# A masked attention kernel with two query halves per phase in place of all queries at once

**Trace summary.** One profiled execution on the slowest core, in us unless ns is written; L12 is line 12 of the kernel. 1 busy time (PEld: TensorE's weight loads), 2 busy tenths in 40 slices (PEclk: granted clock), 3 DMA queues, 4 the chain that ended last, 5 costly groups with the idle time before them and its releaser, 6 DMA issues.

```text
span 895.0 us, 15038 instructions
## 1 busy us (share of the span) xinstructions
PE 850.3 (95%) x5320; PEld 430.6 (48%) x5320; DVE 734.4 (82%) x1776; ACT 599.3 (67%) x970; POOL 744.1 (83%) x269
## 2 busy tenths in 40 slices
PE   6789999999999999999999999999999999999884
PEld 2344454454554545455545545545454555555332
DVE  2888788789888988889788898789888897898686
ACT  4666767658776577857776587765778577753551
POOL 2247799997999889997999979998899979999503
PEclk9899999999999999999999999999999999999998
DMA  4210012100230004100141002200041001200021
GB/s 158 83 36 26 12 29 89 48 25 25 71 101 29 13 25 141 48 25 1 27 140 48 25 24 73 98 32 13 25 142 48 26 1 48 71 1 1 1 95 48
DMA packets 39833, 44.09 MB, mean 49 GB/s; under 512 B 1744, under 2 KB 35664, under 8 KB 39760
## 3 DMA queue, kind: packets, MB, share of 16 engines
q1 hardware_dynamic: 39760, 43.13, 15.0%
HBM read 34.73 MB, written 8.39 MB: 48 GB/s over the span
## 4 chain that ended last, share of the span: by engine, by line
PE 78%; DVE 13%; ACT 4%; POOL 3%; issue 1%; DMA 1%; SPq 0%; ACTq 0%; DVEq 0%; POOLq 0%
PE ot_ps L318 21%; PE ps L302 16%; PE ps L341 11%; PE ps L328 9%; PE ps L350 6%; PE ps L371 6%; DVE ps L468 5%; PE ps L306 5%; DVE ps L447 4%; PE ps L360 3%; ACT probs L621 3%; POOL psums L809 3%; DVE psums L456 1%; DMA adj_u<-in_adj_dram 1%; PE ps L334 1%
## 5 line engine op out<-in xcount | busy, mean ns | idle before, releaser
L468 DVE CUSTOM_DVE_ANT_0 ps<-ps,mask_n 128x512 f32<-128x512 f32 x512 | 342.7, 715 | 117.4 <-PE ps L328 117.4
L809 POOL TENSOR_TENSOR psums<-psums,probs 128x2048 f32<-128x2048 f32 x90 | 411.2, 4569 | 21.3 <-ACT probs L621 11.6
L621 ACT ACTIVATE probs<-ps 128x512 f32<-128x512 f32 x512 | 279.2, 595 | 127.7 <-DVE ps L447 123.7
L447 DVE TENSOR_TENSOR ps<-ps,mask_t 128x512 f32<-128x512 f32 x512 | 322.8, 699 | 12.5 <-PE ps L306 12.5
L318 PE MATMUL ot_ps<-probs,v_sb 128*64 128x512 f32 x1024 | 248.5, 606 | 0.0
L302 PE MATMUL ps<-staged 64*128 64x512 f32 x1536 | 227.0, 399 | 9.8 <-ACT probs L621 8.3
L302 PEld LDWEIGHTS ps<-staged 64*128 64x128 f32 x1536 | 146.7, 186 | 49.1 <-ACT probs L621 17.1
L328 PE MATMUL ps<-staged 64*128 64x512 f32 x512 | 121.7, 470 | 7.6 <-ACT probs L621 3.2
L809 POOL TENSOR_TENSOR psums<-probs 128x2048 f32<-128x2048 f32 x15 | 68.6, 4576 | 58.4 <-ACT probs L621 58.4
L318 PEld LDWEIGHTS ot_ps<-probs,v_sb 128*64 128x64 f32 x1024 | 62.4, 136 | 108.3 <-issue 105.2
L328 PEld LDWEIGHTS ps<-staged 64*128 64x128 f32 x512 | 51.8, 184 | 115.3 <-issue 68.2
(11 more groups left out here) (66 smaller groups left out, 633.0 us busy)
## 6 DMA issues: line engine op xcount, KB each, us to landing
xt_sb<-in_xt_dram SPq DMA_DIRECT2D x16, 512.0 KB, 4.0
adj_u<-in_adj_dram SPq DMA_DIRECT2D x32, 256.0 KB, 2.8
adj_u<-in_adjt_dram SPq DMA_DIRECT2D x32, 256.0 KB, 2.6
y<-in_x_dram SPq DMA_DIRECT2D x8, 1024.0 KB, 5.5
out_dram<-y SPq DMA_DIRECT2D x16, 512.0 KB, 3.0
wq<-in_wq_dram SPq DMA_DIRECT2D x1, 256.0 KB, 2.7
wk<-in_wk_dram SPq DMA_DIRECT2D x1, 256.0 KB, 5.1
wv<-in_wv_dram SPq DMA_DIRECT2D x1, 256.0 KB, 3.0
```

What stands on the lines that cost most here:

```text
L447: nc.vector.tensor_tensor(out=banks[h][:], in0=banks[h][:], in1=mask_t[:, j, f * HALF:(f + 1) * HALF], op=ALU.add).then_inc(S["masked"], 1)
L468: nc.vector.tensor_tensor_reduce(out=banks[h][:], in0=banks[h][:], in1=mask_n[:, i, f * HALF:(f + 1) * HALF], scale=1.0, scalar=-3.0e38, o ...
L621: nc.scalar.activation(probs[j % RING][:, h, f * HALF:(f + 1) * HALF], banks[h][:], ACT.Exp, scale=SCALE).then_inc(S["p_ready"], 1)
L809: nc.gpsimd.tensor_tensor(out=psums[:], in0=(probs[0] if j == 1 else psums)[:], in1=probs[j % RING][:], op=ALU.add).then_inc(S["sum_done"], 1)
```

**Timings so far.**

| what | before |
|---|---|
| median of three executions | 898.6 us |
| the profiled execution's own time | 896.73 us |
| its span in the profile | 895.0 us |
| TensorE (PE) busy | 850.3 us, 95% |
| GpSimd (POOL) busy | 744.1 us, 83% |
| VectorE (DVE) busy | 734.4 us, 82% |
| ScalarE (ACT) busy | 599.3 us, 67% |
| PE's share of the chain that ended last | 78% |

**Reference program.**

```python
q, k, v = (split_heads(x @ W) for W in (Wq, Wk, Wv))
sim = jnp.einsum('bhid,bhjd->bhij', q, k) * 64 ** -0.5
sim = jnp.where(adj[:, None], sim, -jnp.finfo(sim.dtype).max)
attn = jax.nn.softmax(sim, axis=-1)
out = jnp.einsum('bhij,bhjd->bhid', attn, v)     # heads joined again
x = _layernorm(x + out @ Wo + bo)                # over the last axis, eps 1e-5
```

**Change tried.** Each phase is split into blocks n = 0 to 7: blocks 0 to 3 take the first 512 queries with two key tiles each, blocks 4 to 7 the other 512. Maxima of a query half are computed in the half phase before its scores: in blocks 0 to 3 those of this phase's second half, in blocks 4 to 7 those of the next phase's first half. Transposing the maxima, `mrow`, row sums, normalisation, bias and layer norm are done for each half. `mrow` holds one half, `staged` has three buffers in place of four, and ScalarE's part in writing `mrow` goes to VectorE. GpSimd adds blocks of half the size in two steps. The prologue computes the maxima of the first half alone. In the last phase the output product of the first half moves ahead of the tail, and the tail works on quarters of the queries. The diff is cut to its core.

```diff
@@ -19,40 +19,49 @@
 EPS = 1e-5
-LAST_SUMS = {3: (1,), 4: (2,), 5: (3, 4), 6: (5,), 7: (6,)}
 def phase_order(pp):
-    begin = {0: [("v", 2)], 1: [("o", 3)]}[pp]
+    begin = {0: {0: [("o", 1)], 4: [("o", 2)]}, 1: {0: [("prj", (3, 1))], 4: [("prj", (3, 2))]}}[pp]
     extra = {
-        0: {1: [("v", 3)], 2: [("prj", 0)], 3: [("prj", 1)], 4: [("prj", 2)], 5: [("prj", 3)], 6: [("o", 0), ("o", 1)], 7: [("o", 2)]},
-        1: {1: [("prj", 0), ("agg", 0)], 2: [("prj", 1)], 3: [("v", 0), ("scale", 0)], 4: [("prj", 2), ("scale", 2)],
-            5: [("v", 1), ("scale", 4)], 6: [("scale", 6)], 7: [("prj", 3)]},
+        0: {1: [("v", 2)], 2: [("v", 3)], 3: [("prj", (0, 2))], 5: [("o", 3)], 6: [("prj", (1, 2))], 7: [("prj", (2, 2)), ("agg", 1)]},
+        1: {1: [("prj", (0, 2)), ("scale", 4)], 2: [("prj", (1, 2)), ("scale", 6)], 3: [("prj", (2, 2))], 5: [("v", 0)], 6: [("v", 1)],
+            7: [("o", 0)]},
     }[pp]
-    after = {0: {7: [0, 1]}, 1: {0: [2, 3]}}[pp]
-    order = [("mt", 0)] + begin
-    for j in range(8):
-        order += [("max", (j, 0)), ("s", (j, 0)), ("s", (j, 1)), ("max", (j, 1))]
-        order += [("st", c) for c in after.get(j, [])]
-        order += [("att", j - 1)] if j else [("att_before", 7), ("raw", 0), ("l", 0), ("l", 1)]
-        order += extra.get(j, [])
-        if j in (1, 2, 4, 6):
-            order.append(("conv", j // 2))
+    after = {0: {1: [("st", 0)], 2: [("st", 1), ("agg", 0)], 5: [("st", 2), ("scale", 0)], 6: [("st", 3), ("scale", 2)]}, 1: {}}[pp]
+    order = []
+    for n in range(8):
+        if n % 4 == 0:
+            order += [("mt", n // 4)] + begin[n]
+        order += [("max", (n, 0)), ("s", (n, 0)), ("s", (n, 1)), ("max", (n, 1))] + after.get(n, [])
+        order += [("att", n - 1)] if n else [("att_before", 7)]
+        if n % 4 == 0:
+            order.append(("raw", 0 if n else 1))
+        if n % 4 == 1:
+            order.append(("l", 0 if n > 4 else 1))
+        order += extra.get(n, [])
+        order += [("conv", c) for c in CONV_AT[pp].get(n, [])]
     return order
+CONVS = [(0, False), (1, False), (2, False), (0, True), (3, False), (1, True), (2, True), (3, True)]
+CONV_AT = [{0: [6], 1: [7], 7: [0]}, {1: [1], 3: [2], 5: [3], 6: [4], 7: [5]}]
 ORDERS = [phase_order(0), phase_order(1)]
-PROLOGUE = [("conv", (0, False), 1), ("prj", 0, 0), ("prj", 1, 0), ("conv", (1, False), 1), ("prj", 2, 0), ("prj", 3, 0)]
-for _i, _more in enumerate([[("prj", 0, 1)], [("prj", 1, 1), ("conv", (2, False), 1)], [("prj", 2, 1)],
-                            [("prj", 3, 1), ("conv", (3, False), 1)], [("v", 0, 1), ("conv", (0, True), 1)], [("v", 1, 1)],
-                            [("conv", (1, True), 1)], [("conv", (2, True), 1)]]):
-    PROLOGUE += [("max", (_i, 0), 1), ("max", (_i, 1), 1)] + _more
+PROLOGUE = [("prj", (0, 1)), ("prj", (1, 1)), ("conv", 0), ("prj", (2, 1)), ("prj", (3, 1)), ("conv", 1)]
+for _n, _more in zip(range(4, 8), [[("prj", (0, 2)), ("prj", (1, 2))], [("conv", 2), ("prj", (2, 2)), ("conv", 3), ("prj", (3, 2))],
+                                   [("v", 0), ("conv", 4)], [("v", 1), ("conv", 5)]]):
+    PROLOGUE += [("max", (_n, 0))] + _more[:len(_more) // 2] + [("max", (_n, 1))] + _more[len(_more) // 2:]
+LOW_AFTER = [{(0, 2): 3, (1, 2): 6, (2, 2): 7}, {(3, 1): 0, (0, 2): 1, (1, 2): 2, (2, 2): 3, (3, 2): 4}]
...
-        mrow = sb("mrow", [P, N], F32R)
+        mrow = sb("mrow", [P, HALF], F32R)
-        staged = [sb(f"staged{i}", [P, 4, N], F32R) for i in range(4)]
+        staged = [sb(f"staged{i}", [P, 4, N], F32R) for i in range(3)]
...
         v_sb = sb("v_sb", [P, T, D])
-        probs = [sb(f"probs{i}", [P, 2, N]) for i in range(RING)]
-        psums = sb("psums", [P, 2, N])
+        probs = [sb(f"probs{i}", [P, 2, 2, HALF]) for i in range(RING)]
+        psums = sb("psums", [P, 2, 2, HALF])
...
+        def max_of(s, n):
+            return s + n // 4, (n + 4) % T
...
+                if n % 4 == 0 and a == 0:
+                    pe.wait_ge(S["mrow_done"], n_half(s, f))
...
+            def attend_tile(s, n, a):
+                pp, j, f = s % 2, 2 * (n % 4) + a, n // 4
                 if j == 0 and s > 0:
-                    pe.wait_ge(S["ot_raw"], n_half(s - 1, 1))
-                if j % 2 == 0 and pp == 0:
-                    pe.wait_ge(S["v_ready"], s * 2 + (j // 2 + 1))
-                for f in range(2):
-                    pe.wait_ge(S["p_ready"], n_unit(s, j, f, 1))
-                    fs = slice(f * HALF, (f + 1) * HALF)
-                    for h in range(2):
-                        c = (pp * 2 + h) * DH
-                        last = nc.tensor.matmul(ot_ps[h * DH:(h + 1) * DH, f], v_sb[:, j, c:c + DH],
-                                                probs[j % RING][:, h, fs], start=(j == 0), stop=(j == T - 1))
-                last.then_inc(S["pv_done"], 1)
-            def maxima(s, r, i, f, banks):
...
+            def row_sums(s, f, bank):
+                pe.wait_ge(S["sum_done"], n_sum(s, 4 * f + 3))
                 for h in range(2):
-                    qs = slice(f * HALF, (f + 1) * HALF)
-                    last = nc.tensor.matmul(bank[h * DH:(h + 1) * DH, :], ones[:], psums[:, h, qs], start=True, stop=not after)
-                    if after:
-                        last = nc.tensor.matmul(bank[h * DH:(h + 1) * DH, :], ones[:], probs[(T - 1) % RING][:, h, qs],
-                                                start=False, stop=True)
+                    last = nc.tensor.matmul(bank[h * DH:(h + 1) * DH, :], ones[:], psums[:, h, f], start=True, stop=True)
                 last.then_inc(S["l_full"], 1)
...
+            end = 2 * B - 1
+            bank, = take("o", 1, B, 0)
+            output(1, bank)
+            banks = [take("l", 1, B, 0)[0], take("l", 1, B, 0)[0]]
+            attend_tile(end, T - 1, 0)
+            pe.wait_ge(S["sum_done"], n_sum(end, T - 2))
+            for c in range(2):
+                qs = slice(c * HALF // 2, (c + 1) * HALF // 2)
+                for h in range(2):
+                    nc.tensor.matmul(banks[c][h * DH:(h + 1) * DH, 0:HALF // 2], ones[:], psums[:, h, 1, qs], start=True, stop=False)
+                for h in range(2):
+                    nc.tensor.matmul(banks[c][h * DH:(h + 1) * DH, 0:HALF // 2], ones[:], probs[(T - 1) % RING][:, h, 0, qs],
+                                     start=False, stop=False)
+            pe.wait_ge(S["p_ready"], n_unit(end, T - 1, 1, 1))
+            for c in range(2):
+                qs = slice(c * HALF // 2, (c + 1) * HALF // 2)
+                for h in range(2):
+                    last = nc.tensor.matmul(banks[c][h * DH:(h + 1) * DH, 0:HALF // 2], ones[:], probs[(T - 1) % RING][:, h, 1, qs],
+                                            start=False, stop=True)
+                last.then_inc(S["l_full"], 1)
+            attend_tile(end, T - 1, 1).then_inc(S["pv_done"], 1)
+            for c in range(2, 4):
                 bank, = take("o", c, B, 0)
-                pe.wait_ge(S["n_done"], 2 * B - 1 + c // 2)
-                pe.wait_ge(S["half_done"], 2)
+                pe.wait_ge(S["half_done"], 2 * (c - 1))
                 output(c, bank)
...
-            def sum_tile(j):
-                dve.wait_ge(S["p_ready"], n_unit(2 * B - 1, j, 1, 1))
-                if j == 1:
-                    dve.wait_ge(S["l_full"], n_half(2 * B - 2, 1))
-                else:
-                    dve.wait_ge(S["sum_done"], (2 * B - 1) * (T - 1) + (j - 1))
-                nc.vector.tensor_tensor(out=psums[:], in0=(probs[0] if j == 1 else psums)[:], in1=probs[j % RING][:],
-                                        op=ALU.add).then_inc(S["sum_done"], 1)
-            def maxima(s, b, i, f, banks):
-                if f == 0:
+            def sum_block(n):
+                for a in range(2):
+                    dve.wait_ge(S["p_ready"], n_unit(2 * B - 1, n, a, 1))
...
+                if i % 4 == 3 and a == 1:
+                    f = i // 4
                     dve.wait_ge(S["max_red"], n_max(s, i, 1, 1))
-                    if s > 0:
-                        dve.wait_ge(S["mt_full"], s)
+                    if s + f > 0:
+                        dve.wait_ge(S["mt_full"], n_half(s, f) - 1)
                     for at in (0, DH):
-                        nc.vector.tensor_reduce(m[:, at:at + 2 * T], mx[:], AX_X, ALU.max).then_inc(S["m_done"], 1)
-            def rows(s, bank):
-                dve.wait_ge(S["mt_full"], s + 1)
-                rows = slice(0, DH + 2 * T)
-                nc.vector.tensor_tensor(out=mrow[rows, 0:HALF].rearrange("p (t q) -> p t q", q=P),
-                                        in0=bank[rows, 0:P].rearrange("p (a q) -> p a q", a=1).to_broadcast([DH + 2 * T, T // 2, P]),
-                                        in1=place[rows, 0:T // 2].to_broadcast([DH + 2 * T, T // 2, P]),
-                                        op=ALU.mult).then_inc(S["mrow0_done"], 1)
```

(218 more changed lines are left out.)

331 lines of the change are left out of this document (139 added, 192 removed).

**Forecast.** The prediction took TensorE to bound the kernel between prologue and tail. It summed 898.6 + 8 - 7 - 8 = 891.6 us, said 890 because moved work should fill some of the last phase's idle time, and gave 881 to 903.

**Outcome.** Slower: a run takes 6.5% more time than it did.

The changed kernel took 956.55 us (median of four executions, 955.23 to 957.4) against 898.0 us before (median of four): a ratio of 1.0652, with a 95% interval of 1.0632 to 1.0671. The profiled execution has a span of 954.9 us, against 895.0 us. The prediction was 890 us, between 881 and 903.

The account below looks back on a forecast made before the run.

Parts of the forecast that it names:

- TensorE bounds the steady part: Between prologue and tail: TensorE, busy 104.5 of 105 us a graph, sets the pace; the change takes no matmul away there.
- 7 us for twice the transpositions and 1 us for waits: Between prologue and tail: 16 more transpositions of the maxima add about 7 us, waits perhaps 1 us.
- 7 us saved in the prologue: Prologue: 16 of VectorE's 32 reductions move into phases, counted as 6 us, plus 1 us for a clock that dips less.
- 8 us saved in the last phase and tail: Tail: narrower reciprocal 1.7 us, half the output product 4.3, quarters and half layer norm some 4; about 2 go to earlier products.
- The way to the other side: GpSimd, per graph: grows to 104 of 105 us; waits pushing it to 108 end near 910 us; chance of slower 0.16.

**Why the prediction was wrong.**

The main cause: in the changed schedule ScalarE's scaling of the layer norm comes at block 1 of the second phase, but GpSimd makes what it needs only behind the normalisation of the phase before. The prediction held that TensorE would go on setting the pace and priced no such wait. In the graph that was looked at ScalarE stops 6.0 us, TensorE runs out of PSUM banks and stops 6.3 us, and then works at least 4 us at 0.50 of its clock. A graph takes 115.8 us in place of 104.5. With the layer norm steps put first on GpSimd the kernel fell from 956.55 to 920.75 us; with the scaling put early into the old kernel, which has none of this change, that one rose from 896.12 to 934.66 us. With the scaling moved to a later block in the changed kernel, this stop was gone too and the time was 930.3 us.

The second cause is GpSimd's load. Once the stop is gone, GpSimd is busy 102.8 of a graph's 110.0 us and has twice the instructions to start (69 in place of 35). With work taken from it on top of that order (the bias added to 16 of 256 columns, the reciprocals refined for 64 of 512 queries) GpSimd was busy 88.4 us, the time was 893.84 us and a graph 107.4 us. That run also shortens the normalisation, on which ScalarE and the row sums of a phase hang, so load and the length of its steps are not told apart. Moving one bias add instead of taking it away gave 2.8 us. In the changed kernel's own order, with the first stop still there, taking away most of the bias add's work alone gave 2.6 us (953.99 us): it takes little of the loss while the stop is there.

The spans of the profiled executions, cut at the first write of `mrow` and at the one that opens the last phase, give the sum in us:

| stretch | before | changed | layer norm steps first | and lighter GpSimd |
|---|---|---|---|---|
| to the first `mrow` | 40.0 | 32.3 | 32.4 | 30.7 |
| to the last phase's | 781.0 | 851.3 | 817.7 | 798.1 |
| last phase and tail | 74.0 | 71.3 | 70.0 | 62.0 |
| span | 895.0 | 954.9 | 920.1 | 890.8 |

In the middle 70.3 us are lost (851.3 - 781.0). Putting the layer norm steps first takes back 33.6 us of them (851.3 - 817.7) and lightening GpSimd 19.6 us; 17.1 us are left, which are put down to the halves themselves (twice the transpositions, and the waits at the boundaries). The last two parts are estimates, as the lightened GpSimd has less to do (88.4 us a graph) than in the kernel before (97.2). The first row also holds the landing of the first input, which differed by up to 1.5 us between these executions.

Point by point:

- That TensorE bounds the steady part, and that nothing there but the transpositions and 1 us of waits counts, 8 us in all: this is the step that failed; the middle lost 70.3 us. It was true of the kernel before (TensorE busy 104.5 of 105 us), and was carried over to a new order of work without following what ScalarE and GpSimd wait for in that order. The diff showed it: the scaling at block 1, and on GpSimd the layer norm steps behind block 0's adds and a normalisation.
- 7 us for twice the transpositions and 1 us for waits: the first is confirmed at 6.2 us (13.5 against 7.3 us busy), the second is too small. With GpSimd lightened a graph is 2.9 us longer than before, 0.8 us of it transpositions (6.2 us over eight graphs); TensorE's waits there are 2.2 us, against 0.5 us in a graph before. The two longest, 0.8 and 0.4 us, come some 4 us into a half phase, where scores wait for a bank that ScalarE must first copy a projection out of.
- 7 us saved in the prologue, as 16 of VectorE's reductions leave it and part of TensorE's work stays: measured 7.7 us (40.0 - 32.3). The size was right, and so was the reason: before, the chain of waits runs over VectorE's reductions from 20 to 39 us. In the changed kernel it runs over TensorE's matmuls, projections above all, up to 27.4 us (busy 14.88 of the 15 us from 15 to 30 us), and over VectorE's only behind that.
- 8 us saved in the last phase and tail: 2.7 us in the changed kernel (74.0 - 71.3), since a stop falls into the last phase too: its first half takes 29.8 us, and 22.0 us with the layer norm steps first. Without these 7.8 us the saving would be about 10 us (an estimate). With the layer norm steps first it is 4.0 us all the same, as the last row sums then wait for GpSimd's adds, and with a lighter GpSimd 12.0 us, on less work. So the saving seems to exist, but no run with GpSimd's full work shows it.
- The way to the other side, an overloaded GpSimd at 108 us a graph and 910 us in all, was the right mechanism in the second place: 110.0 us a graph and 920.75 us once the stop is gone. Its load was foreseen well (104 us; the runs show 102.8). It was the reason given for a slower kernel, whose chance was put at 0.16; taking work from GpSimd gave back 19.6 of the 70.3 us of the middle, and the stop, which the prediction did not name, 33.6. That the kernel came out slower is not a hit of this rival.

The Trainium skill says of TensorE's clock, in "TensorE: Matmul & The Clock Gate", section "What's actually happening", that it has two states, half and full, set by how busy the array has been. By that rule a stop costs more than its own length, and the trace agrees: 0.50 after the stop, 1.00 ahead of it, and the same eight matmuls in 3.68 us and in 1.89 us.

The Trainium skill's "GPSIMD Engine Reference", section "Elementwise — side-by-side cycle accounting", lists 4497 ns for an add of 2048 float32 and names a cost of starting each instruction. This case has 4569 ns for 2048 elements and 2375 ns for 1024, so 181 ns more for two halves. A graph has 28 such adds in place of 14, so this is 2.5 us of it (an estimate), somewhat under half of GpSimd's growth from 97.2 to 102.8 us.

**What to carry to other kernels.**

A busy share of 99% says which engine bounds the schedule that was measured, not the next one. When a change reorders fixed in-order queues, take each cross-engine wait and ask what stands ahead of its producer in the producer's own queue; a cheap instruction, here 0.2 us, can hold up all engines. And look at the second-fullest engine before cutting its work into twice as many pieces: here GpSimd went from 97 to 103 us in a graph of 105.

**What the runs showed of the hardware.**

TensorE's granted clock was 1.00 ahead of a stop of 6.3 us, had a mean of 0.86 in the stretch that holds the stop, and was 0.50 in the 4 us behind it, where eight matmuls took 3.68 us in place of 1.89. Behind a stop of 4.4 us, in the old kernel with the scaling put early, the same eight matmuls took 3.68 us too. Behind a stop of 3.1 us, in the changed kernel with the scaling moved later, 16 matmuls for the values took 3.61 us, against 1.90 elsewhere; the granted clock, the figure behind GpSimd's busy time and count, was 0.53 there:

```profile
455.90:459.50 3.60, 3.60 (x20) 2.18 (x16) 0.00 (x0) 1.85 (x3) 3.60 (x3) 0.53 0.25 88
```
